# Attention distances loaded earlier, and one product per chunk for the sums and factors of edges that cross groups

**Profiler page.** How to read it: one execution, slowest core, us unless ns; L and a number is a source line. 1 busy time by engine, 2 the same in 40 slices (tenths; PEclk the granted TensorE clock), 3 DMA queues, 4 the chain that set the end, 5 groups by cost and what they waited for, 6 DMA issues and landing times. The chain is left out here.

```text
span 4402.1 us, 75347 instructions
## 1 busy us (share of the span) xinstructions
PE 3694.5 (84%) x14348; PEld 2313.8 (53%) x14349; DVE 2690.1 (61%) x5987; ACT 1026.3 (23%) x2937; POOL 2690.7 (61%) x2782
## 2 busy tenths in 40 slices
PE   5977777777878778776999999997989999999977
PEld 2434444444434434434666666665656666666654
DVE  4233333333334343335888888887468888888875
ACT  1300000000000000002333333332333333333321
POOL 0067777777577777774666666663046666666631
PEclk9978889898687777778999999999999999999987
DMA  4444444444243333334666666663156666666620
GB/s 146 135 145 123 134 123 124 133 124 128 91 120 114 119 114 118 114 115 146 191 196 194 194 193 194 195 191 103 66 156 194 195 193 194 193 194 192 194 86 24
DMA packets 253278, 648.95 MB, mean 147 GB/s; under 512 B 68167, under 2 KB 109766, under 8 KB 248094
## 3 DMA queue, kind: packets, MB, share of 16 engines
q0 software_dynamic: 176128, 541.37, 42.7%
q1 hardware_dynamic: 69098, 80.44, 5.8%
q10 hardware_dynamic: 7908, 25.70, 1.7%
HBM read 578.84 MB, written 68.44 MB: 147 GB/s over the span
## 5 line engine op out<-in xcount | busy, mean ns | idle before, releaser
L957 POOL DMA_INDIRECT c_rows<-table,c_index x1368 | 1303.5, 953 | 604.4 <-issue 307.9
L1041 PE MATMUL bank<-c_rows,c_onehot 128*128 128x256 f32 x2736 | 1065.6, 504 | 418.5 <-DMA c_rows<-table,c_index 325.0
L1041 PEld LDWEIGHTS bank<-c_rows,c_onehot 128*128 128x128 f32 x2736 | 548.8, 233 | 937.4 <-DMA c_rows<-table,c_index 403.4
L849 POOL DMA_INDIRECT t1a_rows<-table,t1a_index x688 | 684.5, 995 | 517.0 <-ACT t1a_index L831 231.3
L985 DVE TENSOR_TENSOR OWN<-OWN,bank 128x256 f32 x684 | 288.0, 421 | 1024.4 <-PE bank L1041 978.4
L849 POOL DMA_INDIRECT t0a_rows<-table,t0a_index x688 | 680.4, 989 | 349.7 <-issue 159.2
L1274 PE MATMUL bank<-t1a_weighted,t1a_onehots 128*128 128x288 f32 x1376 | 417.0, 426 | 2.0 <-DVE t1a_weighted L1214 1.9
L1274 PE MATMUL bank<-t0a_weighted,t0a_onehots 128*128 128x288 f32 x1376 | 417.0, 426 | 2.0 <-DVE t0a_weighted L1214 1.9
L1245 PE MATMUL bank<-OWN,t0a_onehots 128*128 x1376 | 365.5, 388 | 31.6 <-issue 31.2
L1245 PE MATMUL bank<-OWN,t1a_onehots 128*128 x1376 | 364.2, 387 | 31.1 <-issue 30.7
L978 DVE TENSOR_TENSOR c_onehot<-iota_free,local 128x256 f32<-128x256 f32 x684 | 286.2, 418 | 37.9 <-issue 21.2
(11 more groups left out here) (293 smaller groups left out, 4486.3 us busy)
## 6 DMA issues: line engine op xcount, KB each, us to landing
c_rows<-table,c_index POOLq DMA_INDIRECT x1368, 2.7
table<-p_stage ACTq DMA_DIRECT2D x20, 1008.0 KB
table<-c_stage SPq DMA_DIRECT2D x20, 1008.0 KB
t0a_resets<-step_resets SPq DMA_DIRECT2D x344, 32.1 KB
t1a_resets<-step_resets SPq DMA_DIRECT2D x344, 32.1 KB
t0a_rows<-table,t0a_index POOLq DMA_INDIRECT x688, 3.7
t1a_rows<-table,t1a_index POOLq DMA_INDIRECT x688, 3.7
table<-c_stage SPq DMA_DIRECT2D x20, 504.0 KB
```

The source lines that it names most:

```text
L849: nc.gpsimd.indirect_dma_start(out=rows[:, U.slot, u, 0:width], out_offset=None, in_=table, in_offset=bass.IndirectOffsetOnAxis(ap=index_n ...
L957: nc.gpsimd.indirect_dma_start(out=rows[:, U.slot, u, :], out_offset=None, in_=table, in_offset=bass.IndirectOffsetOnAxis(ap=index_now[:, ...
L1041: last = nc.tensor.matmul(bank[U.r % 2][:, 0:D], onehot[:, U.slot, u, :], rows[:, U.slot, u, :], start=(u == 0), stop=(u == STEPS - 1))
```

**Starting point.**

| | us |
|---|---|
| median of 3 runs | 4407.92 |
| profiled execution, own time | 4403.95 |
| its span in the trace | 4402.1 |

**Task.**

```python
def _hgt_layer(x, Wk, Wq, Wv, Wa, Watt, Wmsg, pri, skip, src, dst, etype):
    ...
    a = (kw * q_e).sum(-1) * pri[:, etype].T / np.float32(np.sqrt(D))
    amax = jax.ops.segment_max(a, dst, num_segments=n)
    ea = jnp.exp(a - amax[dst])
    att = ea / jax.ops.segment_sum(ea, dst, num_segments=n)[dst]
    h = jax.ops.segment_sum(m * att[:, :, None], dst, num_segments=n).reshape(n, H * D)
    h = h @ Wa
    alpha = jax.nn.sigmoid(skip)
    return h * alpha + x * (1.0 - alpha)
```

**Modification.** The rows of the distances are loaded seven units ahead, at the second unit of a batch, as soon as the distances of that batch have been made; the first two batches' rows are loaded ahead of the loop. Behind the stages, the factor for a group's last edge is shifted by one entry, so that it stands with the next group's first edge. The sums (288 columns) and the factors (32 columns) lie side by side, and one one-hot pick of the first edge's node serves both, where there were two picks and two products per chunk of 128 groups. The sums start at 1e-30 in the column of the weights, so the bound ahead of the reciprocal goes. The two first picks move behind the scans. The rename of spill to sums in the attention stage is left out below.

```diff
-        end_nodes = sb("end_nodes", [P, NT, CHUNKS * 2])
+        end_nodes = sb("end_nodes", [P, NT, CHUNKS])
...
-                        for k, edge in enumerate((0, STEPS * P - 1)):
-                            sp.dma_start(end_column[0:n, b * 2 + k:b * 2 + k + 1],
-                                         of_groups[b * P:b * P + n, edge:edge + 1],
-                                         allow_slow_non_contiguous=True).then_inc(ends_in, 16)
+                        sp.dma_start(end_column[0:n, b:b + 1], of_groups[b * P:b * P + n, 0:1],
+                                     allow_slow_non_contiguous=True).then_inc(ends_in, 16)
...
-                        soon = U.shift(BATCH)
-                        if U.c == 0 and soon.exists:
-                            load_terms(soon.w, soon.turn, U.n)
+                        soon = U.shift(2 * BATCH - 1)
+                        if U.c == 1 and soon.exists:
+                            if not soon.fixed or soon.w > 1:
+                                load_terms(soon.w, soon.turn, U.n + BATCH - 1)
...
                     load_terms(0, 0, 0)
+                    load_terms(1, 1, 0)
...
                     v.memset(AGG[:], 0.0).then_inc(cleared, 1)
                     dve.wait_ge(cleared, 1)
+                    v.memset(AGG[:].rearrange("p t (h w) -> p t h w", w=HW)[:, :, :, DH], TINY).then_inc(cleared, 1)
+                    dve.wait_ge(cleared, 2)
...
-                spill = t("spill", [P, CHUNKS, SUM])
-                last_less = t("last_less", [P, CHUNKS, H])
+                spill = t("spill", [P, CHUNKS, SUM + H])
...
-                        for k, (cols, rhs) in enumerate(((slice(0, SUM), spill), (slice(SUM, SUM + H), last_less))):
-                            for b in range(CHUNKS):
-                                last = nc.tensor.matmul(into[:, cols], pick[0:chunk(b), j % PICKS, b, k, :],
-                                                        rhs[0:chunk(b), b, :], start=(b == 0), stop=(b == CHUNKS - 1))
+                        for b in range(CHUNKS):
+                            last = nc.tensor.matmul(into[:, 0:SUM + H], pick[0:chunk(b), j % PICKS, b, :],
+                                                    spill[0:chunk(b), b, :], start=(b == 0), stop=(b == CHUNKS - 1))
...
-                    nc.scalar.activation(less[:].rearrange("p g k -> p (g k)"), most[:, :], ACT.Exp).then_inc(exped, 1)
+                    nc.scalar.activation(less[:, 1:1 + ENTRIES], most[:, :], ACT.Exp).then_inc(exped, 1)
...
                     def choose(j):
-                        shape = [P, CHUNKS * 2, P]
+                        shape = [P, CHUNKS, P]
...
-                    for j in range(PICKS):
-                        choose(j)
+                    v.memset(less[:, 0:1], 0.0)
...
                     assert n[0] == LESS_AT
+                    choose(0)
                     dve.wait_ge(exped, 1)
-                    v.scalar_tensor_tensor(less[:, :, 1], less[:, :, 1], -1.0, last_apart[0:H, :], ALU.add,
-                                           ALU.mult).then_inc(exped, 1)
+                    lasts = less[:, 1:1 + ENTRIES].rearrange("p (g k) -> p g k", k=2)[:, :, 1]
+                    v.scalar_tensor_tensor(lasts, lasts, -1.0, last_apart[0:H, :], ALU.add, ALU.mult).then_inc(exped, 1)
+                    choose(1)
                     dve.wait_ge(turned_less, 1)
...
-                        v.tensor_scalar(below[:, k], total[:, :, DH], 1e-30, None, ALU.max).then_inc(bounded, 1)
-                        dve.wait_ge(bounded, j + 1)
-                        v.reciprocal(below[:, k], below[:, k]).then_inc(inverted, 1)
+                        v.reciprocal(below[:, k], total[:, :, DH]).then_inc(inverted, 1)
```

More of the change, by code:

```diff
@@ L26 @@
 BIG = 1e38
+TINY = 1e-30
 MAGIC = 1.5 * 2 ** 23
@@ L411, in list_steps @@
                 end_node = t("end_node", [P, NG, 2])
-                end_column = t("end_column", [P, CHUNKS * 2])
+                end_column = t("end_column", [P, CHUNKS])
                 tile_start = t("tile_start", [P, NT])
@@ L769, in _ @@
                     link(v.tensor_scalar(tile_start[:, :], node_tiles, float(NPT), None, ALU.mult))
-                    dve.wait_ge(ends_in, 16 * CHUNKS * 2)
-                    cells = [P, NT, CHUNKS * 2]
+                    dve.wait_ge(ends_in, 16 * CHUNKS)
+                    cells = [P, NT, CHUNKS]
                     v.tensor_tensor(end_nodes[:], end_column[:, None, :].to_broadcast(cells),
@@ L1121, in attend @@
                 weighted = t("weighted", [P, 2, BATCH, STEPS, H, HW])
-                spill = t("spill", [P, BATCH, H * HW])
+                sums = t("sums", [P, BATCH, H * HW])
                 pace, index_ready = s("pace"), s("index_ready")
@@ L1130, in attend @@
                 queried, multiplied, scored = s("queried"), s("multiplied"), s("scored")
-                messages_ready, summed, spill_kept, added = s("messages_ready"), s("summed"), s("spill_kept"), s("added")
+                messages_ready, summed, sums_kept, added = s("messages_ready"), s("summed"), s("sums_kept"), s("added")
                 scores_turned, forth_ready, guard_ready = s("scores_turned"), s("forth_ready"), s("guard_ready")
@@ L1163, in step @@
                         if done.exists:
-                            sp.wait_ge(spill_kept, done.n + 1)
-                            sp.dma_start(spilled[done.at(), :], spill[P - 1:P, done.c, :]).then_inc(row_out[done.c], 16)
+                            sp.wait_ge(sums_kept, done.n + 1)
+                            sp.dma_start(spilled[done.at(), :], sums[P - 1:P, done.c, :]).then_inc(row_out[done.c], 16)
                     sp.wait_ge(terms_cleared, 1)
                     load_terms(0, 0, 0)
+                    load_terms(1, 1, 0)
                     loads = load_next(sp, loaded)
@@ L1199, in step @@
                             agg = AGG[:, done.tile(dve), :].rearrange("p a c -> p (a c)")
-                            dve.wait_ge(spill_kept, done.n + 1)
+                            dve.wait_ge(sums_kept, done.n + 1)
                             need(dve, added, done.n)
-                            v.tensor_tensor(agg, agg, spill[:, done.c, :], ALU.add).then_inc(added, 1)
+                            v.tensor_tensor(agg, agg, sums[:, done.c, :], ALU.add).then_inc(added, 1)
                         if U.exists:
@@ L1271, in step @@
                             pe.wait_ge(messages_ready, late.n + 1)
-                            need(pe, spill_kept, late.n - 1)
+                            need(pe, sums_kept, late.n - 1)
                             for u in range(STEPS):
@@ L1324, in step @@
                                 act.wait_ge(row_out[done.c], done.w * 16)
-                            nc.scalar.copy(spill[:, done.c, :], sum_bank[done.r % 2][:, 0:H * HW]).then_inc(spill_kept, 1)
+                            nc.scalar.copy(sums[:, done.c, :], sum_bank[done.r % 2][:, 0:H * HW]).then_inc(sums_kept, 1)
                         copy_index(act, nc.scalar.copy, U, index2, index_now, index_ready, multiplied)
@@ L1428, in after_attention @@
                 most = t("most", [H, ENTRIES])
-                less = t("less", [H, NG, 2])
-                pick = t("pick", [P, PICKS, CHUNKS, 2, P])
+                less = t("less", [H, 1 + ENTRIES])
+                pick = t("pick", [P, PICKS, CHUNKS, P])
                 merged = t("merged", [P, 2, SUM])
@@ L1438, in after_attention @@
                 spill_ready, gate_ready, gate_exped = s("spill_ready"), s("gate_ready"), s("gate_exped")
-                picked, corrected, scaled_up, joined, bounded, inverted, divided = (
-                    s(k) for k in ("picked", "corrected", "scaled_up", "joined", "bounded", "inverted", "divided"))
+                picked, corrected, scaled_up, joined, inverted, divided = (
+                    s(k) for k in ("picked", "corrected", "scaled_up", "joined", "inverted", "divided"))
                 turned, kept, multiplied, scaled, mixed = (
@@ L1467, in _ @@
                     for b in range(CHUNKS):
-                        sp.dma_start(spill[0:chunk(b), b, :], spilled[b * P:b * P + chunk(b), :]).then_inc(spill_in, 16)
+                        sp.dma_start(spill[0:chunk(b), b, 0:SUM], spilled[b * P:b * P + chunk(b), :]).then_inc(spill_in, 16)
                     if following:
@@ L1502, in _ @@
                             last = nc.tensor.matmul(bank[5][0:chunk(b), (b * 2 + k) * H:(b * 2 + k + 1) * H],
-                                                    less[:, b * P:b * P + chunk(b), k],
+                                                    less[:, 0:ENTRIES].rearrange("p (g k) -> p g k", k=2)[:, b * P:b * P + chunk(b), k],
                                                     ident[0:H, 0:H], start=True, stop=True)
@@ L1622, in choose @@
                     def choose(j):
-                        shape = [P, CHUNKS * 2, P]
+                        shape = [P, CHUNKS, P]
```

(8 more changed lines are left out.)

**Outcome.** The kernel now needs 2.7% less time.

The kernel takes 4285.61 us (median of 4 runs, 4283.92 to 4294.31) against 4407.56 us before (median of 4 runs, 4403.06 to 4409.22). The ratio is 0.9729, with a 95% interval of 0.9712 to 0.9746: 122 us less, faster than the range that was given (4310 to 4368 us).

What follows compares the result with a forecast made beforehand. TensorE was taken as tightest in the attention stages, VectorE following closely; 38 us there, 18 and 8 us behind the layers and 1 to 2 us ahead summed to 66 us, giving 4340 us, 8 times in 10 between 4310 and 4368.

Steps and rivals of the forecast that it cites:

- at that clock: Behind the second layer: six products of 320 columns take 3.61 us against 3.85 us, saving 0.24 us a tile.
- 18 us plus 1 or 2 us ahead of it: Behind the second layer: 0.9 us a tile, 18 us in 20 tiles; two picks leaving the path ahead, 1 to 2 us.
- the risen clock: Last stage: products at the first layer's speed, 1.8 us instead of 3.6, up to 30 us more; one chance in four.
- the waits for the distance rows: Attention stages: loading three units earlier removes TensorE's wait, 0.29 us a batch, 50 us over both layers.
- That cut: Attention stages: VectorE's own work nearly as long as the batch, so three quarters of 50 us counted, 38 us.
- The forecast way to a slower kernel: Attention stages: early rows delay resets and row gathers 0.6 us a batch, costing 100 us, ending near 4440 us; slower 0.02.
- 8 were counted: Behind the first layer: products take 1.80 us against 2.21 us for both sets, 0.4 us a tile, 8 us.
- The 1 to 2 us counted ahead of the last stage: Ahead of the stage behind the second layer: two picks leave the path, 1 to 2 us.
- The halved picks and the dropped bound: Behind the second layer, each tile: halved picks save about 0.45 us, the dropped bound and its handoff 0.22 us.

**Why the prediction was wrong.**

The direction was right and the size was not: 66 us were forecast, 122 us came. Two terms were mis-sized. The main cause of the 122 us: the two attention stages lost 57.7 us, as TensorE no longer waited for the distance rows, and the stage behind the second attention layer, the last stage, lost 50.3 us, of which 30.1 us are TensorE's clock, which no longer fell there.

**The main miss: the clock in the last stage.** The prediction said that, behind the second layer, six products of 320 columns (three chunks, two matmuls for each in the trace) would cost 3.61 us "at that clock", against 3.85 us for both sets before: 0.24 us a tile. It held TensorE's clock at what it had been. They cost 1.89 us. Before, six wide products took 3.25 us behind the second layer and 1.62 us behind the first: the clock stood at the lower of its two levels (1.2 and 2.4 GHz) for the wide products of every tile (the shortest single one 684 ns, against a median of 406 ns behind the first layer), after TensorE had waited 0.46 us for a copy and 1.13 us for the picks. The change left 0.46 and 0.54 us of waiting, and the mean granted clock of the stage went from 0.72 to 0.98. The stage went from 131.4 to 81.1 us between its first and last pick products, a gain of 50.3 us where 18 us plus 1 or 2 us ahead of it had been counted. Of the 50.3 us, 30.1 us are the clock: the kernel before, with nothing changed but four products per tile that fill TensorE's wait and that nobody reads, took 101.3 us there at a clock of 0.99. The other 20.2 us are the shorter chain at full clock: picks 0.40 us and the bound and its handoff 0.22 us (with both put back a tile at full clock took 4.86 instead of 4.23 us), the joined products 0.43 us (found by splitting them again), 1.05 us a tile over the 19 steps from the first tile to the last, 20.0 us. The prediction gave the risen clock one chance in four and up to 30 us, the right size, and left it out of the sum.

The Trainium skill, "TensorE: Matmul & The Clock Gate" (Part 1: The HAM clock gate), says that a clock gate runs the engine at half or at full rate and that how busy the engine has been lately chooses. The trace agrees: before, the same six products took 3.25 us in the last stage and 1.62 us behind the first layer. The same page, under "HAM oscillation — how this bites in real kernels", describes a loop that waits in every turn and so starts each turn at half rate. The last stage before did that, at 6.83 us a turn, though its waits, 0.46 and 1.13 us, are shorter than the 3 to 5 us that the page draws for that loop; here the measurement decides.

**The second miss: the attention stages.** The prediction took the waits for the distance rows to be worth 50 us and cut that to 38 us, since VectorE's own work was nearly as long as a batch. That cut is the step that failed; nothing had to be cut. The stages lost 28.4 and 29.3 us, 57.7 us in all, 0.34 us in each of 172 batches; with the earlier loads alone, everything else as before, they lost 29.4 and 25.8 us. A trace of the same attention code in the kernel with the filling products took 10.4 us less for the two stages than the trace of before, so the gain is known to some 10 us; both figures, 47.3 and 57.7 us, are above the 38 us, and the 50 us lie between them. VectorE was no second limit (busy 713.13 of 800 us before, 739.41 after), and the lines of before hinted at it: it stood idle 34.2 us in 75 batches, 0.46 us a batch, for sums that TensorE made right behind those distances, which is more than the 0.29 us a batch that TensorE waited. VectorE's wait fell from 39.4 to 4.1 us in the first stage, so VectorE moved up with TensorE. Most of that time was the one delay counted at a second engine.

**What was right.** The rows of the distances were late because of when they were issued: issued 10.2 us ahead of their use instead of 3.5 us, they left one wait of 12.2 us, at the start of the stage. The forecast way to a slower kernel, early rows that delay the resets and gathers by 0.6 us a batch (a size that no row gave), did not come: in the first stage the gathers landed after 3.7 us at the median, before and after, and VectorE waited for resets once, 6.7 us, in the first batch. Behind the first layer, where the clock was full before, the products came to 1.78 us (1.80 forecast), and the stretch gave 9.9 us where 8 were counted (with the old products it took 142.4, 145.9 and 146.9 us in three traces, and 132.5 us after). The 1 to 2 us counted ahead of the last stage came to 0.3 us: from the last weighting to the first pick product 18.2 us before, 17.9 after. The halved picks and the dropped bound were worth 0.40 + 0.22 us a tile in the last stage, as counted (0.45 and 0.22).

With the two terms at their measured size, 57.7 + 9.9 + 50.3 us make 117.9 us; the two spans differ by 117.5 us, the median times by 122 us.

What stays open is why either half of the change behind the second layer, the shorter wait or the one product in place of two, is enough or nearly enough for the clock. With one product per chunk of 128 groups and the long wait (1.17 us) it fell in some tiles; with two products and the short wait (0.51 us) it did not fall past the first tiles; with two products and the long wait (1.13 us) it fell in every tile. The runs show that filling the wait brings it back, not what the chip counts.

**What to carry to other kernels.**

Before a product's cost is carried over from the old trace, read the granted clock of that stretch: the same product at another place in the trace shows what it costs at the other level. Where a serial loop runs at the lower clock, what keeps the clock up can be worth more than the work removed (30.1 against 20.2 us here), and a few products that fill TensorE's wait tell cheaply how much.

Where a second engine looks nearly full, see what its idle time waits for: if that is the engine being sped up, the two can move together, and the gain need not be cut as long as that engine's own work still fits in the shorter turn (here VectorE was busy 92% of the time after).

**What the runs showed of the hardware.**

With waits of 0.46 and 1.13 us in a tile of 6.83 us, TensorE's clock fell in every tile; with 0.46 and 0.24 us, the filled case, it stayed at 0.99. That stage, with four more products per tile, took 30.1 us less. The length of the wait did not decide alone: with one product per chunk of 128 groups and a wait of 1.17 us the six matmuls took 1.89 us in most tiles and 3.23 to 3.53 us in four.
